# Odd units of the last five expert batches: exponentials by head on ScalarE, from the score bank, with accumulated sums

### What does this kernel compute?

```python
def expert_step(acc, params):
    qw, qb_, kw, kb_, vw, vb_, ow, ob_, g = params
    q = (x @ qw.T + qb_).reshape(B, S, H, Dh).transpose(0, 2, 1, 3)
    k = (x @ kw.T + kb_).reshape(B, S, H, Dh).transpose(0, 2, 1, 3)
    v = (x @ vw.T + vb_).reshape(B, S, H, Dh).transpose(0, 2, 1, 3)
    scores = jnp.einsum('bhqd,bhkd->bhqk', q, k) * scale
    p = jax.nn.softmax(scores, axis=-1)
    o = jnp.einsum('bhqk,bhkd->bhqd', p, v)
    o = o.transpose(0, 2, 1, 3).reshape(B, S, E) @ ow.T + ob_
    return (acc + o * g[..., None], None)
```

### What was edited?

In the odd units of batches 11 to 15 (units 23, 25, 27, 29 and 31) VectorE no longer subtracts the maximum from the scores. It multiplies the 8 maxima by minus the scale, and ScalarE then takes eight exponentials of 64 columns each straight from PSUM bank 1, with this value as bias and with the head's sum accumulated, so that VectorE's sum of that unit is gone too. TensorE's next scores wait for these exponentials in place of the subtraction.

```diff
@@ l1f_vector
                         o.link(v.tensor_reduce(m, scores, AX.X, ALU.max))
+                        if u % 2 and u >= LATE_UNIT:
+                            v.tensor_scalar(m, m, -SCALE8, None, ALU.mult).then_inc(m_sub, 1)
+                            continue
                         if u >= 4:
                             v.wait_ge(m_pt, u - 3)
...
                         v.wait_ge(m_exp, u + 1)
-                        o.link(v.tensor_reduce(total, pair_p[u % 4].rearrange("p (h k) -> p h k", h=8), AX.X, ALU.add))
+                        if u % 2 == 0 or u < LATE_UNIT:
+                            o.link(v.tensor_reduce(total, pair_p[u % 4].rearrange("p (h k) -> p h k", h=8), AX.X, ALU.add))
                         o.link(v.reciprocal(inv, total))
@@ l1f_tensor
-                    for hh in range(2):
-                        if b >= 1:
-                            pe.wait_ge(m_sub, 2 * (b - 1) + hh + 1)
+                    if b >= 1:
+                        pe.wait_ge(m_sub, 2 * (b - 1) + 1)
+                        pe.wait_ge(m_sub if 2 * b <= LATE_UNIT else m_exp, 2 * (b - 1) + 2)
@@ new, called by l1f_scalar in place of its wait and exponential
+        def pair_exp_scalar(a, u):
+            a.wait_ge(m_sub, u + 1)
+            if u % 2 == 0 or u < LATE_UNIT:
+                a.activation(pair_p[u % 4], pair_p[u % 4], ACT.Exp, scale=SCALE8).then_inc(m_exp, 1)
+                return
+            for h in range(8):
+                ins = a.activation(pair_p[u % 4][:, SEQ * h:SEQ * h + SEQ], bank[1][:, SEQ * h:SEQ * h + SEQ], ACT.Exp,
+                                   bias=rowmax[:, 8 + h:9 + h], scale=SCALE8, accum_out=rsum[:, 8 + h:9 + h])
+            ins.then_inc(m_exp, 1)
```

More of the change, by code:

```diff
@@ L821, in attend_tensor @@
                         if i == 0:
-                            pe.wait_ge(m_sub, 2 * BATCH)
+                            pe.wait_ge(m_exp, 2 * BATCH)
                     else:
@@ L1346, in build @@
         QUARTERS = 4
+        LATE_UNIT = 22
         kq = KBD[:, 0:4096].rearrange("p (r h k) -> p r h k", r=2, h=PAIRS_H)
@@ L1668, in l1f_scalar @@
                             piece_scalar(a, n)
-                        a.wait_ge(m_sub, u + 1)
-                        a.activation(pair_p[u], pair_p[u], ACT.Exp, scale=SCALE8).then_inc(m_exp, 1)
+                        pair_exp_scalar(a, u)
                 for n in todo[0:1]:
@@ L1684, in l1f_scalar @@
                         u = 2 * b + k
-                        a.wait_ge(m_sub, u + 1)
-                        a.activation(pair_p[u % 4], pair_p[u % 4], ACT.Exp, scale=SCALE8).then_inc(m_exp, 1)
+                        pair_exp_scalar(a, u)
                     for n in todo[1:3] if k == 0 else todo[3:4]:
```

### What did one profiled run look like?

One profiled execution on the slowest core, in us unless ns is written; L12 is line 12 of the kernel. 1 busy time (PEld: TensorE's weight loads), 2 busy tenths in 40 slices (PEclk: granted clock), 3 DMA queues, 4 the chain that ended last, 5 costly groups with the idle time before them and its releaser, 6 DMA issues. The chain is left out here.

```text
span 461.7 us, 11096 instructions
## 1 busy us (share of the span) xinstructions
PE 401.9 (87%) x4316; PEld 270.5 (59%) x4316; DVE 366.3 (79%) x1106; ACT 219.0 (47%) x492; POOL 178.4 (39%) x185
## 2 busy tenths in 40 slices
PE   3786988799899989699998787699879998999996
PEld 2534766466575557476676665356545556666574
DVE  5788995799989697878887997969977987667563
ACT  1267964555435664356553333256534323634522
POOL 4202659242234279358669546637010300002010
PEclk9988899999989999899998899979999999998799
DMA  8900000000000000000000000000000000000000
GB/s 320 423 11 1 1 2 0 2 1 4 1 1 1 2 1 1 2 3 2 3 1 1 4 2 1 0 3 27 23 1 0 2 1 0 1 1 1 0 24 23
DMA packets 5063, 10.44 MB, mean 23 GB/s; under 512 B 530, under 2 KB 3730, under 8 KB 4628
## 3 DMA queue, kind: packets, MB, share of 16 engines
q1 hardware_dynamic: 5012, 9.74, 5.5%
HBM read 9.21 MB, written 0.52 MB: 21 GB/s over the span
## 5 line engine op out<-in xcount | busy, mean ns | idle before, releaser
L1423 PE MATMUL bank<-HT,pack 128*128 128x256 f32 x128 | 38.2, 409 | 7.9 <-ACT KBD L1436 7.7
L1472 POOL TENSOR_TENSOR scratch<-scratch,probs 128x512 f32<-128x512 f32 x28 | 35.2, 1270 | 6.8 <-ACT scratch L1445 6.8
L1013 ACT ACTIVATE probs<-probs 128x512 f32<-128x512 f32 x32 | 20.1, 631 | 24.9 <-DVE probs L1054 24.9
L1423 PEld LDWEIGHTS bank<-HT,pack 128*128 128x128 f32 x128 | 21.4, 195 | 15.2 <-ACT KBD L1436 10.8
L1542 DVE TENSOR_TENSOR probsT<-bank,probs 128x512 f32<-128x512 f32 x32 | 20.5, 682 | 9.5 <-PE bank L1639 9.5
L1515 DVE TENSOR_REDUCE rowmax<-bank 128x8 f32<-128x512 f32 x32 | 21.7, 680 | 7.2 <-PE bank L1593 7.1
L1706 POOL TENSOR_TENSOR KT<-KT,KBD 128x512 f32<-128x512 f32 x16 | 16.7, 1042 | 27.2 <-DVE KBD L1531 26.9
L1899 POOL TENSOR_SCALAR var_eps<-mean_var 128x4 f32<-128x4 f32 x6 | 1.8, 308 | 63.4 <-DVE mean_var L1889 63.4
L1682 ACT COPY probsT<-bank 128x512 f32<-128x512 f32 x32 | 18.7, 586 | 14.8 <-PE bank L1619 14.6
L1050 DVE TENSOR_REDUCE rowmax<-bank 128x8 f32<-128x512 f32 x32 | 22.0, 686 | 4.1 <-PE bank L835 3.6
L1054 DVE TENSOR_TENSOR probs<-bank,rowmax 128x512 f32<-128x512 f32 x32 | 22.1, 692 | 2.1
(11 more groups left out here) (378 smaller groups left out, 1119.5 us busy)
## 6 DMA issues: line engine op xcount, KB each, us to landing
pack<-in_pack SPq DMA_DIRECT2D x1, 2048.0 KB, 13.0
pack<-in_pack SPq DMA_DIRECT2D x1, 1736.0 KB, 18.2
pack<-in_pack SPq DMA_DIRECT2D x1, 1163.5 KB, 8.4
pack<-in_pack SPq DMA_DIRECT2D x1, 576.5 KB, 5.0
X<-in_x SPq DMA_DIRECT2D x1, 512.0 KB, 4.1
ctxT<-in_ctxt SPq DMA_DIRECT2D x1, 512.0 KB
pack<-in_pack SPq DMA_DIRECT2D x1, 512.0 KB, 13.8
QT<-in_ctx SPq DMA_DIRECT2D x1, 512.0 KB
```

The source lines that it names most:

```text
L1013: a.activation(PB[:, at:at + HALF], PB[:, at:at + HALF], ACT.Exp).then_inc(a_exp, 1)
L1423: ins = pe.matmul(out[:, 0:2 * P], W("e_k" if kind == "K" else "e_q", P * i, P), HT[:, 2 * P * q:2 * P * q + 2 * P], start=True, stop=True)
L1472: g.tensor_tensor(qx[:, q % 2, i].rearrange("p b (s k) -> p b s k", s=2), qs[q_count(n) % 4].rearrange("p (b k) -> p b k", b=4)[:, :, None ...
```

### How long did it take before?

| what | before |
|---|---|
| time, median of 3 runs | 461.83 us (461.68 to 462.43) |
| profiled execution: its own time, its span | 463.59 us, 461.7 us |
| busy PE, DVE, ACT, POOL over the span | 87%, 79%, 47%, 39% |
| expert stage, first and last maximum (L1515) | 148.1 and 278.3 us |

### What happened to the run time?

Change in run time: +1.7%.

The changed kernel took 470.06 us (469.15 to 470.47, 4 runs), the one before 462.13 us beside it; the ratio is 1.0168, with a 95% interval of 1.0142 to 1.0195. So the change costs 7.9 us. The profiled executions are 6.4 us apart, in time (469.97 and 463.59 us) as in span (468.1 and 461.7 us).

A forecast was written before the change was run, and what follows sets the result against it. VectorE was taken to set the pace in the last batches. Adding 1.2 to 2 us in batches 12 and 14 each, 0.6 to 1.4 in 13, about 1 in 15, up to 0.5 in 11 gave 4 to 7 us: 466.8 us, range 463.6 to 470.2.

The forecast's parts named there:

- VectorE's freed time turns into a wait for ScalarE: Late batches: VectorE, relieved of about 1.1 us a step, waits for ScalarE's odd exponentials before its reciprocal, gate multiply and mask.
- Batch 15, forecast at about 1 us: Batch 15's step: predicted to grow by about 1 us, as part of the total of 4 to 7 us.
- Batches 12 and 14, forecast at 1.2 to 2 us each: Steps of batches 12 and 14: each predicted to grow by 1.2 to 2 us.
- The mis-sized term: ScalarE's odd unit: eight small exponentials with sums at 0.35 to 0.45 us each, 2.8 to 3.6 us a unit.
- Batch 13, forecast at 0.6 to 1.4: Batch 13's step: predicted to grow by 0.6 to 1.4 us, with idle time ahead of the mask taking up a part.
- the forecast's own sum: Batch 13, from its first maximum: exponentials end at 5.5 to 6.3 us, gate multiply at 6.1 to 6.9, before at 4.96.
- the 0.7 us of idle time ahead of the mask: Batch 13: some 0.7 us of idle time ahead of the mask takes up a part of the delay.
- the full engine: VectorE sets the pace in the last batches: busy 5.87 of 6.08 us in batch 12's step, 6.22 of 7.09 in 13's.
- batch 11's wait for TensorE: Batch 11: VectorE's wait for TensorE hides most of the cost, leaving up to 0.5 us.
- The way to the other side: Small exponentials overlap, under 0.2 us each; freed 1.1 us counts in three or four steps: about 458.8 us; chance of faster 0.07.

### Why was the prediction right on the side and within its range, and wrong on the cause?

The forecast was 466.8 us with a range of 463.6 to 470.2: 5.0 us above the 461.83 it started from, where the change cost 7.9. The measured 470.06 lies in the range, at its very edge, and slower it is. The cause was another than the one forecast for most of the time. In what follows a batch's step runs from its first maximum on VectorE to the next batch's, batch 15's up to VectorE's first rope multiply, and the four steps are those of batches 12 to 15: 24.13 us before and 31.16 after.

- **What the time went to.** The main cause is that TensorE's scores of the next batch must wait until ScalarE's last small exponential has read score bank 1, instead of for a subtraction: TensorE loses its lead, falls idle, comes onto the path and runs partly at half clock there. Shown by one wait: a kernel with small exponentials, read from SBUF behind VectorE's subtraction, whose scores wait only for that subtraction took 462.87 us (1.002 of the kernel before), the same kernel with the late wait 469.99 us (1.014). That one wait is worth 6.8 us there, of the 7.9 that the change cost.
- **The step that failed: "VectorE's freed time turns into a wait for ScalarE", taken as the whole cost.** That wait is real (1.65 to 2.05 us a step from batch 12 on), but costs only 1.4 us over the four steps. This is read from a kernel like the changed one, with TensorE's rope projections moved behind the transposes of batch 15, in an execution at full clock: its four steps took 25.51 us against 24.13. The forecast never followed the changed wait of TensorE, though the diff shows it.
- **Batch 15, forecast at about 1 us, cost 4.35 us** (9.23 us against 4.88). Scores that had started 3 us ahead of VectorE's need now came behind the exponentials, and the rope projections stand between them and the transposes. At full clock this order is worth 1.6 us: 27.14 us for the four steps with the projections in their place and TensorE's gaps filled by added matmuls, 25.51 with the projections moved.
- **The clock was not in the sum at all.** Behind TensorE's wait of 1.80 us in batch 15 the granted clock was 0.50, and the two rope projections (matmuls of 512 columns for the next attention layer, four records in the trace) took 4.0 us where before they took 2.15. With added matmuls filling TensorE's gaps the kernel took 466.17 us, each of its six runs faster than the changed kernel's fastest; in its trace the clock stayed at 1.00 in all four steps, which fell by 4.0 us (31.16 to 27.14). So of 7.0 us in the trace about 4.0 is the clock, 1.6 the projections on the path and 1.4 ScalarE's length. That split is from one execution of each kernel.
- **The Trainium skill on the clock.** The Trainium skill's page "TensorE: Matmul & The Clock Gate" (What's actually happening) says that a monitor sets the clock gate by how busy the engine has been of late, down to half rate. The changed kernel's trace agrees: TensorE was busy for 1.89 us of the 4.90 up to 277.60, and then the granted clock was 0.50. But in the kernel with the projections moved it was busy for the same 1.89 of 4.90 us, and the clock stayed at 1.00, so these 4.90 us alone don't settle it.
- **Batches 12 and 14, forecast at 1.2 to 2 us each, cost 0.54 and 0.99 us,** and 0.46 of the 0.99 is VectorE's wait for TensorE's late scores. The mis-sized term is ScalarE's unit: eight exponentials with sums were estimated at 2.8 to 3.6 us and took 2.48, since one starts every 0.29 us although the two instructions of each last 0.33 and 0.22. They also started earlier in the step, 2.44 us behind batch 14's first maximum where the one before had started at 2.76.
- **Batch 13, forecast at 0.6 to 1.4, cost 1.15, by luck.** By the forecast's own sum the gate multiply ends 1.1 to 1.9 us later, and less the 0.7 us of idle time ahead of the mask that is 0.4 to 1.2; with 2.48 us for the unit it comes to 0.1. At full clock the step cost 0.04 us (7.13 against 7.09, projections moved). The rest of the 1.15 came with a granted clock of 0.85. The total came near because what the forecast had too much for ScalarE stood in for the wait and the clock that it left out, and that is luck as well.
- **The Trainium skill on ScalarE.** The Trainium skill's page "ScalarE: Activation LUTs" (What ACT_TABLE_LOAD costs) gives 186 ns plus 0.833 ns a column and some 93 ns more for a pointer operand: an estimate of 239 and 332 ns for 64 columns. The runs agree, with medians of 240 ns without a bias and 330 to 336 with one.
- **What held.** VectorE did stop being the full engine (5.87 us busy in batch 12's step before, 4.78 after), batch 11's wait for TensorE hid that batch's part completely (11.28 us against 11.29), and the next layer started later by the whole of it (7.1 us).
- **The way to the other side** needed exponentials under 0.2 us each; they came every 0.29.

What stays open is why one execution's clock falls in a given step and another's doesn't. With the rope projections moved behind the transposes and nothing else different from the change, runs took between 464.51 and 470.67 us. Nor does the clock fall only behind the late wait: it was 0.72 in batch 12's step of the kernel before, which took the same 6.08 us as batch 14's at 1.00, and 0.79 in batch 13's step of the kernel whose scores wait only for the subtraction, which took 8.06 us. The Trainium skill's page "TensorE: Matmul & The Clock Gate" (What's actually happening) also says that the monitor's watch is not aligned with the start of a kernel, so that one kernel can differ from run to run; no run here shows the monitor itself. A score bank of its own for the odd late units, which would let ScalarE read PSUM without holding TensorE, was not tried.

### What carries over to other kernels?

When work moves so that a buffer is read later, follow the engine that refills it before the one that gave the work away: a lead of some microseconds can vanish even where that engine looks far from busy, and all that stands behind the wait in its order comes onto the path. Look at the granted clock in each stretch where TensorE now waits, since time at half rate can cost more than the wait. Eight small instructions in place of one are priced by the interval at which they start, accumulator reads included (0.29 us here, 2.48 us for the eight).

### What did the runs show of the hardware that was not expected?

- Behind a wait of only 1.80 us the granted clock was 0.50 in the changed kernel, and behind the same work and the same wait it was 1.00 in the kernel with the rope projections moved: TensorE had been busy for 1.89 of the 4.90 us before in both, so these 4.90 us do not settle the clock by themselves.
- Matmuls whose results nobody reads, sized to TensorE's gaps, made the kernel 3.9 us faster than without them (466.17 against 470.06 us), with the clock at 1.00 in all four steps of the profiled execution. Three matmuls of 512 columns in a gap of 1.8 us were too long at 2.84 us, and that kernel took 467.4 us.
- An accumulated sum on ScalarE shows as an instruction of its own, 187 ns behind an exponential from SBUF and 224 to 230 ns behind one from PSUM with a bias. In part it overlaps with its neighbours: a pair starts every 0.24 us from SBUF without bias and every 0.29 us from PSUM with one.
